# A decoder layer's softmax denominators: the last 128-column piece of every head pair moves from VectorE and GpSimd to TensorE

## The chip, the cores and the metric

The kernel runs on one core of a Trainium2 chip. Its figure is the device time of one execution in microseconds: 3463.84 us, the median of three runs (3463.18 to 3467.03). The engines of the core are TensorE (PE in the rows; its weight loads are PEld), VectorE (DVE), ScalarE (ACT), GpSimd (POOL) and SyncE (SP, which issues the DMAs). They run side by side, each one its own instructions in order, and wait for one another on semaphores.

## The reference

The input x (2 x 1024 x 128) is normalised, and two branches are added to it. One is a gated recurrence followed by attention with 16 heads of 8. The other is a decoder of four layers. It takes most of the time, and the change lies in it:

```
for l in range(4):
    h = rms(x) ; q, k, v = h@wq, h@wk, h@wv      # 16 query heads, 4 key/value heads of 64
    q, k = rope(q), rope(k)
    scores = q k^T / 8, causal
    attn = softmax(scores)                       # exp(score - shift) / sum over the keys
    x = clip(x + (attn v) @ wo)
    x = clip(x + moe(rms(x)))                    # 8 experts, the best 2 of them weighted
```

What matters here is the softmax's sum over the keys, one for each query and head. The keys lie on the 128 partitions, so the sum has two stages: blocks of 128 keys are added to each other element by element, and one product with a matrix of ones then adds over the partitions.

## The kernel before

A layer is one block of the program: an attention part, then the experts. The attention part goes over 32 pairs (PAIRS): two batches, two halves of 512 queries (qc), two key heads' groups and four query heads for each; a pair is two heads, at i = 0 and i = 1. A pair has one step per block of 128 keys (STEPS): the pairs with qc = 0 have 3 steps, those with qc = 1 have 7, 160 in a layer. The last step of each pair is a double one (is_double). It takes the last two key blocks at once: the first counts for the last 256 queries, the second, because of the causal mask, for the last 128 only. products(s) lists the two: (0, 256, 0) and (1, 384, 384), which are the block, the first query and the column in the tile.

What a step s does, by engine:

- TensorE: score(s) (lines 1219 and 1229) forms the scores of the step; mix(s - 2) (line 1249) multiplies the probabilities of two steps ago with the values; around them stand "units" (tensor_unit): projections (line 745), coarse scores of a later pair (line 765), the turned maxima (line 806), the output product (line 787) and the denominators (line 801).
- ScalarE: exponentials(s) (line 1128) writes e^score into prob_sum[h % 3] for the first key block of pair h, and into probs[s % 5] for the others.
- GpSimd: mask(s) (line 1038) zeroes the triangle above the diagonal; sines (lines 522 and 525) are a part of the rotation; add(s - 2) (line 1050) adds probs into prob_sum for head i = 1; store (line 1057) multiplies the mixed values by the reciprocals.
- VectorE: add(s - 2) (line 917) adds probs into prob_sum for head i = 0; then come the units: maxima of the coarse scores (lines 563 and 565), the rest of the rotation (lines 515 and 545).

In a double step each of the two add functions issues two instructions: 128 x 256 for the first block and 128 x 128 for the second. Elsewhere it issues one, 128 x 512 or 128 x 384.

The unit "denominators" of pair h stands at step last_step(h) + 4 (DEN_LAG). Its two products of ones with prob_sum (line 801) wait for s_add_v and s_add_p, the counts of both engines' additions up to the pair's last step. ScalarE turns the sums into reciprocals (lines 659 and 661), which GpSimd's store waits for. Where units stand is fixed when the program is built, by schedule() with due steps and weights (wanted, weight_of); it looks neither at the additions nor at a unit's number of products. Of the last pair, 31, the denominators stand behind the first product of the experts (PE_LATE).

A probs tile is written again five steps later. Before that, ScalarE waits for the mix and for both engines' additions of that step. VectorE's first two gated products of the experts (line 960) write into the same room as probs[0] and probs[1], and wait for the end of GpSimd's additions.

Of the kernel before, what the change touches and what calls it, by code (L numbers as in the profile page):

```python
# [113 lines left out]

def adds_until(s):

    return sum(len(products(k)) for k in range(s + 1) if STEPS[k][1] > 0)


def last_step(h):  # L120
# [610 lines left out]
def tensor_unit(pe, m, plan, n):  # L731
# [48 lines left out]
    elif kind == "output":  # L780

        bq, piece = unit[1:3]
        per = SPAN_PAIRS // OUTPUT_PIECES
        pe.wait_ge(m.s_load_wo, 16)
        pe.wait_ge(m.s_stored, bq * SPAN_PAIRS + (piece + 1) * per)
        for k in range(piece * per, (piece + 1) * per):
            mm = pe.matmul(to[:, :], m.wo[:, k, :], mixed_of(m, bq * SPAN_PAIRS + k), start=(k == 0),
                           stop=(k == SPAN_PAIRS - 1))
        mm.then_inc(m.s_unit, 1)
    elif kind == "return":  # L790
        pe.wait_ge(m.s_wo, unit[1] + 1)
        for i in range(4):
            mm = pe.transpose(to[:, i * P:(i + 1) * P], m.outT[:, i * P:(i + 1) * P], m.ident[:, :])
        mm.then_inc(m.s_unit, 1)
    elif kind == "denominators":

        h = unit[1]
        pe.wait_ge(m.s_add_v, adds_until(last_step(h)))
        pe.wait_ge(m.s_add_p, adds_until(last_step(h)))
        for i in range(2):  # L800
            mm = pe.matmul(to[i * HD:(i + 1) * HD, :], m.ones[:, :], m.prob_sum[h % 3][:, i, :], start=True, stop=True)
        mm.then_inc(m.s_unit, 1)
    else:
        h = unit[1]
        pe.wait_ge(m.s_max, 2 * plan.ordinal("coarse", n))
        mm = pe.transpose(to[0:8, 0:P], m.maxima[h % 2][:, :, :], m.ident[:, :])
        mm.then_inc(m.s_unit, 1)
# [64 lines left out]
def layer_block(nc, m, d, layer):  # L872
# [8 lines left out]
    with nc.Block() as block:  # L881
# [25 lines left out]
        def _(dve):  # L907
            def add(s):
# [1 line left out]
                h, kt = STEPS[s]  # L910
                dve.wait_ge(m.s_masked if is_diagonal(s) else m.s_probs, masks_until(s) if is_diagonal(s) else s + 1)
                dve.wait_ge(m.s_pv, s - kt + 1)
                for x, q0, column in products(s):
                    if kt > 1:
                        dve.wait_ge(m.s_add_v, adds_until(s - 1) + x)
                    to = m.prob_sum[h % 3][:, 0, q0:]
                    dve.tensor_tensor(to, to, m.probs[s % PROBS][:, 0, column:column + HALF - q0], ALU.add).then_inc(m.s_add_v, 1)  # L917

            picks = [Picks(dve, m, b) for b in range(BATCH)]
            for s in range(STEP_COUNT + ADD_LAG):  # L920
# [31 lines left out]
            def gated(i):  # L952
                dve.wait_ge(m.s_silu, i + 1)
                dve.wait_ge(m.s_up, i + 1)
                if i >= 2:
                    dve.wait_ge(m.s_down_unit, i - 1)
                else:
                    dve.wait_ge(m.s_pv, STEP_COUNT)
                    dve.wait_ge(m.s_add_p, adds_until(STEP_COUNT - 1))
                dve.tensor_tensor(m.act_in[i % 2][:, :], m.up_bank[:, :], m.silu[i % 2][:, :], ALU.mult).then_inc(m.s_gated, 1)  # L960

            def weigh(n):
# [67 lines left out]
        def _(pool):  # L1030
# [10 lines left out]
            def add(s):  # L1041
# [1 line left out]
                h, kt = STEPS[s]  # L1043
                pool.wait_ge(m.s_masked if is_diagonal(s) else m.s_probs, masks_until(s) if is_diagonal(s) else s + 1)
                pool.wait_ge(m.s_pv, s - kt + 1)
                for x, q0, column in products(s):
                    if kt > 1:
                        pool.wait_ge(m.s_add_p, adds_until(s - 1) + x)
                    to = m.prob_sum[h % 3][:, 1, q0:]
                    pool.tensor_tensor(to, to, m.probs[s % PROBS][:, 1, column:column + HALF - q0], ALU.add).then_inc(m.s_add_p, 1)  # L1050

            def store(h):

# [46 lines left out]
        def _(act):  # L1100
# [12 lines left out]
            def exponentials(s):  # L1113
# [8 lines left out]
                else:  # L1122
                    to = m.probs[s % PROBS]
                    if s >= PROBS:
                        act.wait_ge(m.s_pv, s - PROBS + 1)
                        act.wait_ge(m.s_add_v, adds_until(s - PROBS))
                        act.wait_ge(m.s_add_p, adds_until(s - PROBS))
                act.activation(to[:, :, q0:HALF], scores[:, :].rearrange("p (k q) -> p k q", k=2)[:, :, q0:HALF],  # L1128
                               ACT.Exp, scale=1.0 / math.sqrt(HD)).then_inc(m.s_probs, 1)

# [957 lines left out]
```

## Time and profile before

| | |
|---|---|
| median of three runs | 3463.84 us (3463.18 to 3467.03) |
| the profiled execution, own time | 3460.29 us |
| its span, first to last instruction | 3458.6 us |
| mean granted TensorE clock | 0.956 |
| attention part of the second layer | about 1281 to 1825 us of the span |

The span is that of one execution taken by the profiler. Busy times are of that one execution. A matmul's end is modelled, so that its row is longer than its share of the engine: the distance between starts tells more. In rows of the timeline several instructions of one line and form are merged (x4), and a bracket tells how long the engine had been idle before and what ended it. A float32 matmul of the program appears as two records, so the two products of a denominators unit are x4.

### The profile page before, as it was taken

How to read it: one execution, taken by the hardware profiler on the slowest of the kernel's cores; microseconds unless marked ns; L12 is line 12 of the kernel's file. 1: busy time of each engine (PE TensorE's matmuls, PEld its weight loads, DVE VectorE, ACT ScalarE, POOL GpSimd, SP SyncE). 2: the span in 40 equal slices, each digit the busy share in tenths (PEclk: the TensorE clock that was granted, in tenths of full speed). 3: DMA queues.
4: the chain of work that ended last, by engine and by line, in shares of the span. 5: the costliest groups of instructions: out<-in, count | busy, mean ns of one | idle time of the engine just before them, and what ended most of it. 6: DMA issues, size and time to landing. Idle time of an engine off the chain costs nothing. (4 is left out here: it accounts for less than half of the span.)

```text
span 3458.6 us, 52182 instructions
## 1 busy us (share of the span) xinstructions
PE 3008.2 (87%) x17704; PEld 1627.1 (47%) x17704; DVE 2326.5 (67%) x4702; ACT 1646.2 (48%) x2175; POOL 1675.4 (48%) x1746
## 2 busy tenths in 40 slices
PE   5777866988989998999988989899889898989898
PEld 2223223444445864444447744444458544444477
DVE  6436335886886558877875667868856688777654
ACT  4774863444545335455543344455443344454431
POOL 0000005677755228677662256776642376776521
PEclk9998987999999999999999999999999999999999
DMA  2000012001000111001000120010001200100011
GB/s 57 2 11 1 3 26 55 17 20 25 17 12 19 41 54 26 15 22 30 7 16 28 41 53 16 20 28 14 10 19 46 56 17 17 32 20 10 4 33 48
DMA packets 87078, 85.36 MB, mean 25 GB/s; under 512 B 17824, under 2 KB 64032, under 8 KB 86816
## 3 DMA queue, kind: packets, MB, share of 16 engines
q1 hardware_dynamic: 86816, 82.02, 9.2%
q8 instruction: 145, 2.38, 0.3%
q14 instruction: 117, 0.96, 0.1%
HBM read 36.35 MB, written 2.10 MB: 11 GB/s over the span
## 5 line engine op out<-in xcount | busy, mean ns | idle before, releaser
L1128 ACT ACTIVATE probs<-banks 128x1024 f32<-128x1024 f32 (+1 forms) x512 | 496.2, 969 | 508.6 <-PE banks L1229 494.1
L1050 POOL TENSOR_TENSOR prob_sum<-prob_sum,probs 128x512 f32<-128x512 f32 (+3 forms) x640 | 679.2, 1061 | 27.6 <-POOL prob_sum L1050 17.3
L917 DVE TENSOR_TENSOR prob_sum<-prob_sum,probs 128x512 f32<-128x512 f32 (+3 forms) x640 | 577.5, 903 | 132.0 <-POOL probs L1038 59.9
L1249 PE MATMUL banks<-probs,values 128*64 128x512 f32 (+3 forms) x2560 | 508.1, 493 | 0.0
L563 DVE TENSOR_REDUCE earlier<-banks 128x1 f32<-128x512 f32 x512 | 328.0, 681 | 131.0 <-PE banks L765 130.4
L1057 POOL TENSOR_TENSOR mixed<-mixed,recip 128x512 f32<-128x512 f32 x128 | 169.9, 1327 | 446.3 <-ACT recip L661 446.3
L765 PE MATMUL banks<-k_hi,q_hi 64*128 64x512 f32 (+3 forms) x1536 | 321.8, 415 | 64.2 <-DVE maxima L565 17.8
L565 DVE CUSTOM_DVE_ANT_0 unused<-banks,causal 128x128 f32<-128x128 f32 (+3 forms) x512 | 229.4, 484 | 168.0 <-PE banks L765 159.3
L522 POOL TENSOR_TENSOR swapped<-swapped,sin 128x512 f32<-128x512 f32 x160 | 222.2, 1389 | 209.3 <-DMA swapped<-raw 209.2
L1219 PE MATMUL banks<-q_hi,k_hi 64*128 64x512 f32 (+2 forms) x1536 | 289.8, 400 | 38.8 <-PEq L436 15.2
L960 DVE TENSOR_TENSOR probs<-banks,mixed 128x1024 f32<-128x1024 f32 x128 | 156.7, 1224 | 243.0 <-ACT mixed L1153 114.8
L1038 POOL TENSOR_SCALAR_AFFINE_SELECT probs<-probs 128x256 f32<-128x256 f32 x448 | 246.0, 562 | 149.5 <-ACT probs L1128 144.4
L765 PEld LDWEIGHTS banks<-k_hi,q_hi 64*128 64x128 f32 x1536 | 151.0, 190 | 354.4 <-issue 205.0
L1153 ACT ACTIVATE mixed<-banks 128x1024 f32<-128x1024 f32 x128 | 131.5, 1027 | 373.5 <-PE banks L1269 373.2
L565 DVE CUSTOM_DVE_ANT_0 unused<-banks,causal,earlier 128x128 f32<-128x128 f32 (+3 forms) x512 | 260.6, 545 | 58.4 <-PE banks L765 42.8
L1249 PEld LDWEIGHTS banks<-probs,values 128*64 128x64 f32 x2560 | 151.3, 138 | 226.3 <-issue 171.4
L1219 PEld LDWEIGHTS banks<-q_hi,k_hi 64*128 64x128 f32 x1536 | 141.4, 189 | 236.9 <-issue 146.9
L1219 PE MATMUL banks<-q_hi,k_lo 64*128 64x512 f32 (+2 forms) x1536 | 252.7, 350 | 0.0
L1304 PEld LDWEIGHTS banks<-wd,probs 128*128 128x128 f32 x2048 | 245.4, 191 | 14.0 <-issue 6.1
L1219 PE MATMUL banks<-q_lo,k_hi 64*128 64x512 f32 (+2 forms) x1536 | 251.9, 350 | 0.0
L1229 PE MATMUL banks<-shift,shift_one 64*128 64x512 f32 (+1 forms) x1280 | 251.0, 385 | 0.0
L1304 PE MATMUL banks<-wd,probs 128*128 128x128 f32 x2048 | 250.6, 276 | 0.0
(184 smaller groups left out, 5053.9 us busy)
## 6 DMA issues: line engine op xcount, KB each, us to landing
swapped<-raw SPq DMA_DIRECT2D x640, 64.0 KB, 2.0
wgu<-in_wg_dram SPq DMA_DIRECT2D x64, 128.0 KB, 2.1
wgu<-in_wu_dram SPq DMA_DIRECT2D x64, 128.0 KB, 2.3
wd<-in_wd_dram SPq DMA_DIRECT2D x64, 128.0 KB, 2.3
shift<-maxrow SPq DMA_DIRECT2D x256, 2.0 KB
wq<-in_wq_pairs_dram SPq DMA_DIRECT2D x4, 512.0 KB, 3.6
wo<-in_wo_pairs_dram SPq DMA_DIRECT2D x4, 512.0 KB, 3.6
mixed<-in_x_dram SPq DMA_DIRECT2D x2, 512.0 KB, 5.0
```

Source lines behind the costliest of these rows:

```text
L522: pool.tensor_tensor(to, to, m.sin[:, rope_positions(plan.ropes[r])], ALU.mult).then_inc(m.s_sin, 1)
L563: dve.reduce_max(m.earlier[:, i, qb:qb + 1], bank[:, 0:HALF], AX.X).then_inc(m.s_max, 1)
L565: dve.tensor_tensor_reduce(out=m.unused[i][:, 0:keys], in0=bank[:, 0:keys], in1=m.causal[:, HALF - keys:HALF], scale=1.0, scalar=m.earlier ...
L765: mm = pe.matmul(m.bank[plan.banks[n][i]][:, 0:keys], m.q_hi[q_slot(h)][rows, qb * P:(qb + 1) * P], m.k_hi[k_slot(kh)][rows, gp, 0:keys], ...
L917: dve.tensor_tensor(to, to, m.probs[s % PROBS][:, 0, column:column + HALF - q0], ALU.add).then_inc(m.s_add_v, 1)
L1038: pool.affine_select(out=part, in_=part, compare_op=ALU.is_ge, fill=0.0, base=0, pattern=[[0, 2], [1, P]], channel_multiplier=-1).then_inc ...
L1050: pool.tensor_tensor(to, to, m.probs[s % PROBS][:, 1, column:column + HALF - q0], ALU.add).then_inc(m.s_add_p, 1)
L1128: act.activation(to[:, :, q0:HALF], scores[:, :].rearrange("p (k q) -> p k q", k=2)[:, :, q0:HALF], ACT.Exp, scale=1.0 / math.sqrt(HD)).th ...
L1219: pe.matmul(scores[:, i * HALF + column:i * HALF + column + HALF - q0], stationary[rows, gp, t % 4 * P:(t % 4 + 1) * P], moving[rows, q0:H ...
L1229: mm = pe.matmul(to, m.shift_one[rows, :], shift, start=False, stop=True, skip_group_check=True)
L1249: mm = pe.matmul(heads[i * HD:(i + 1) * HD, q0:HALF], m.values[k_slot(kh)][:, (kt + x) % 4, g * HD:(g + 1) * HD], probs[:, i, column:colum ...
L1304: mm = pe.matmul(m.down_bank[:, tt * C:(tt + 1) * C], m.act_in[i % 2][:, tt * P:(tt + 1) * P], m.wd[:, n % WRING, f, :], start=(f == 0 and ...
```

## The change

In a double step VectorE and GpSimd add only the first block (128 x 256). The second block (128 x 128) is not added to prob_sum any more. The denominators unit gets two more products instead: ones with the 128 columns of the probs tile of the pair's last step, added in PSUM to columns 384 to 511 of the first two. With that go four waits: the unit also waits for the mask of the last step (s_masked); ScalarE, before it writes over a probs tile of a last step, waits for that pair's denominators unit (s_unit); VectorE's first two gated products wait for the denominators of the last pair; and adds_until counts one addition a step.

```diff
@@ def adds_until(s)
-    return sum(len(products(k)) for k in range(s + 1) if STEPS[k][1] > 0)
+    return sum(STEPS[k][1] > 0 for k in range(s + 1))
@@ def tensor_unit, kind "denominators"
         pe.wait_ge(m.s_add_v, adds_until(last_step(h)))
         pe.wait_ge(m.s_add_p, adds_until(last_step(h)))
+        pe.wait_ge(m.s_masked, masks_until(last_step(h)))
         for i in range(2):
-            mm = pe.matmul(to[i * HD:(i + 1) * HD, :], m.ones[:, :], m.prob_sum[h % 3][:, i, :], start=True, stop=True)
+            pe.matmul(to[i * HD:(i + 1) * HD, :], m.ones[:, :], m.prob_sum[h % 3][:, i, :], start=True, stop=False)
+
+        _, q0, column = products(last_step(h))[1]
+        for i in range(2):
+            mm = pe.matmul(to[i * HD:(i + 1) * HD, q0:HALF], m.ones[:, :], m.probs[last_step(h) % PROBS][:, i, column:column + HALF - q0],
+                           start=False, stop=True)
         mm.then_inc(m.s_unit, 1)
@@ VectorE's add(s); GpSimd's is changed alike
-                for x, q0, column in products(s):
-                    if kt > 1:
-                        dve.wait_ge(m.s_add_v, adds_until(s - 1) + x)
-                    to = m.prob_sum[h % 3][:, 0, q0:]
-                    dve.tensor_tensor(to, to, m.probs[s % PROBS][:, 0, column:column + HALF - q0], ALU.add).then_inc(m.s_add_v, 1)
+                _, q0, column = products(s)[0]
+                if kt > 1:
+                    dve.wait_ge(m.s_add_v, adds_until(s - 1))
+                to = m.prob_sum[h % 3][:, 0, q0:]
+                dve.tensor_tensor(to, to, m.probs[s % PROBS][:, 0, column:column + HALF - q0], ALU.add).then_inc(m.s_add_v, 1)
@@ VectorE, gated(i), i below 2
                     dve.wait_ge(m.s_add_p, adds_until(STEP_COUNT - 1))
+                    dve.wait_ge(m.s_unit, place["denominators", LAYER_PAIRS - 1] + 1)
@@ ScalarE, exponentials(s), s >= PROBS
                         act.wait_ge(m.s_add_p, adds_until(s - PROBS))
+                        if s - PROBS in LAST_STEPS:
+                            act.wait_ge(m.s_unit, place["denominators", STEPS[s - PROBS][0]] + 1)
```

On TensorE, around the denominators of the second pair of a layer (tiles prob_sum1 and ones), the rows before are:

```order
L1229 MATMUL banks<-shift0,shift_one 128x512 x2
L806 MATMUL banks<-ident,maxima0 8x128
L801 MATMUL banks<-prob_sum1,ones 64x512 x2
L1249 MATMUL banks<-probs2,values0 64x384 x2
L765 MATMUL banks<-k_hi0,q_hi0 128x128 x2
```

and now:

```order
L1238 MATMUL banks<-shift0,shift_one 128x512 x2
L812 MATMUL banks<-ident,maxima0 8x128
L802 MATMUL banks<-prob_sum1,ones 64x512 x2
L806 MATMUL banks<-probs0,ones 64x128 x2
L1258 MATMUL banks<-probs2,values0 64x384 x2
L765 MATMUL banks<-k_hi0,q_hi0 128x128 x2
```

Two products of 128 columns stand between the old two and the mix behind them; nothing else has moved on TensorE, here or anywhere (line numbers are a few higher).

On VectorE, at the additions of the same pair's last step (L565 rows are the maxima of coarse scores), the rows before are:

```order
L917 TENSOR_TENSOR prob_sum1<-prob_sum1,probs0 128x256
L917 TENSOR_TENSOR prob_sum1<-prob_sum1,probs0 128x128
L565 ISA unused0,maxima0<-banks,causal 128x256
L565 ISA maxima0 128x1
L565 ISA unused1,maxima0<-banks,causal 128x256
```

and now:

```order
L923 TENSOR_TENSOR prob_sum1<-prob_sum1,probs0 128x256
L565 ISA unused0,maxima0<-banks,causal 128x256
L565 ISA maxima0 128x1
L565 ISA unused1,maxima0<-banks,causal 128x256
```

The second addition is gone, and the maxima follow the first. On GpSimd, at the additions of the pair after that (AFFINE_SELECT is the mask), the rows before are:

```order
L1038 AFFINE_SELECT probs0<-probs0 128x2x128
L1050 TENSOR_TENSOR prob_sum2<-prob_sum2,probs3 128x256
L1050 TENSOR_TENSOR prob_sum2<-prob_sum2,probs3 128x128
L1038 AFFINE_SELECT probs1<-probs1 128x2x128 x2
L522 TENSOR_TENSOR swapped0<-swapped0,sin 128x512
```

and now:

```order
L1045 AFFINE_SELECT probs0<-probs0 128x2x128
L1057 TENSOR_TENSOR prob_sum2<-prob_sum2,probs3 128x256
L1045 AFFINE_SELECT probs1<-probs1 128x2x128 x2
L522 TENSOR_TENSOR swapped0<-swapped0,sin 128x512
```

The masks of the next double step and the rotation follow the one addition that is left. Each engine changes in this way 128 times, once for each pair of each layer.

## Rows read from the trace of the kernel before

**Rows 1.** The page: busy us (share of the span) and instructions of each engine.
```profile
PE 3008.2 (87%) x17704; PEld 1627.1 (47%) x17704; DVE 2326.5 (67%) x4702; ACT 1646.2 (48%) x2175; POOL 1675.4 (48%) x1746
```

**Rows 2.** Busy times in a stretch, second layer's attention; the columns are named in the row.
```profile
core 0: us, PE busy (x) PEld busy (x) DVE busy (x) ACT busy (x) POOL busy (x), PEclk, DMA share, GB/s
1281.00:1825.00 544.00, 493.54 (x2957) 234.49 (x2956) 415.11 (x859) 265.62 (x376) 374.75 (x391) 0.97 0.10 24
```

**Rows 3.** TensorE's waits and one of VectorE's, same layer: total us, times, longest.
```profile
PE banks L806 <- DVE maxima L565: 20.6, 11, 7.0
PE banks L801 <- POOL prob_sum L1050: 5.5, 7, 1.9
PE banks L765 <- DVE maxima L565: 3.9, 6, 1.5
PE banks L806 <- DVE earlier L563: 3.6, 2, 2.7
PE banks L801 <- DVE earlier L563: 2.1, 1, 2.1
PE banks L765 <- DVE earlier L563: 1.5, 2, 0.9
...
DVE unused L565 <- PE banks L765: 45.8, 33, 6.4
```

**Rows 4.** Instruction groups, same layer: busy us, mean ns, idle before.
```profile
L917 DVE TENSOR_TENSOR prob_sum<-prob_sum,probs 128x128 f32<-128x128 f32 x32 | 25.2, 786 | 1.1
L1050 POOL TENSOR_TENSOR prob_sum<-prob_sum,probs 128x128 f32<-128x128 f32 x32 | 16.8, 526 | 2.5
```

**Rows 5.** Line 917 in two short stretches: shortest, median and longest ns.
```profile
L917 DVE TENSOR_TENSOR prob_sum<-prob_sum,probs x2: 291/356/420, 1343.1 to 1343.5; 128x256 f32<-128x256 f32 x1, 128x128 f32<-128x128 f32 x1
...
L917 DVE TENSOR_TENSOR prob_sum<-prob_sum,probs x2: 1246/1370/1495, 1767.7 to 1769.2; 128x256 f32<-128x256 f32 x1, 128x128 f32<-128x128 f32 x1
```

**Rows 6.** Timeline, TensorE: start us, us; 128-column products of a mix.
```profile
1600.71 0.39 PE L1249 MATMUL banks<-probs,values 128*64 128x128 f32 x4
...
1600.82 0.28 PE L1249 MATMUL banks<-probs,values 128*64 128x128 f32 x2
1601.03 0.39 PE L765 MATMUL banks<-k_hi,q_hi 64*128 64x256 f32 x2
```

**Rows 7.** Timeline, TensorE: a denominators unit and what follows.
```profile
1605.90 1.08 PE L801 MATMUL banks<-prob_sum,ones 128*64 128x512 f32 x4
1606.81 0.81 PE L1249 MATMUL banks<-probs,values 128*64 128x384 f32 x4
```

**Rows 8.** Timeline: denominators that wait for GpSimd's additions.
```profile
1305.73 1.08 PE L801 MATMUL banks<-prob_sum,ones 128*64 128x512 f32 x4 [1.45 <-POOL prob_sum L1050]
...
1319.44 2.05 POOL L1050 TENSOR_TENSOR prob_sum<-prob_sum,probs 128x256 f32<-128x256 f32 x2
...
1321.64 1.08 PE L801 MATMUL banks<-prob_sum,ones 128*64 128x512 f32 x4 [0.77 <-POOL prob_sum L1050]
```

**Rows 9.** Timeline: a TensorE wait for maxima behind both of VectorE's additions.
```profile
1767.72 2.77 DVE L917 TENSOR_TENSOR prob_sum<-prob_sum,probs 128x256 f32<-128x256 f32 x2
1770.42 0.47 DVE L565 CUSTOM_DVE_ANT_0 unused<-banks,causal,earlier 128x256 f32<-128x256 f32 x1
...
1771.00 0.44 PE L765 MATMUL banks<-k_hi,q_hi 64*128 64x384 f32 x2 [1.46 <-DVE maxima L565]
...
1769.01 1.33 POOL L525 TENSOR_TENSOR rotated<-rotated,swapped 128x512 f32<-128x512 f32 x1
1770.30 1.31 POOL L1050 TENSOR_TENSOR prob_sum<-prob_sum,probs 128x256 f32<-128x256 f32 x2
```

**Rows 10.** Timeline: a TensorE wait for maxima with no 128-column addition ahead.
```profile
1483.76 1.28 DVE L563 TENSOR_REDUCE earlier<-banks 128x1 f32<-128x512 f32 x2
1484.96 0.95 DVE L917 TENSOR_TENSOR prob_sum<-prob_sum,probs 128x512 f32<-128x512 f32 x1
1485.84 0.74 DVE L565 CUSTOM_DVE_ANT_0 unused<-banks,causal,earlier 128x512 f32<-128x512 f32 x1
...
1487.40 0.27 PE L806 MATMUL banks<-ident,maxima 128*8 128x128 f32 x1 [1.97 <-DVE maxima L565]
```

**Rows 11.** Timeline: the last pair's denominators among the experts' first products.
```profile
1826.60 1.08 PE L801 MATMUL banks<-prob_sum,ones 128*64 128x512 f32 x4 [0.27 <-POOL prob_sum L1050]
...
1827.73 1.22 DVE L960 TENSOR_TENSOR probs<-banks,mixed 128x1024 f32<-128x1024 f32 x1 [2.56 <-ACT mixed L1153]
1827.75 0.73 PE L1269 MATMUL banks<-k_hi,q_hi 128*128 128x512 f32 x2
...
1829.24 0.62 PE L1269 MATMUL banks<-k_hi,q_hi 128*128 128x512 f32 x2
```

More of the change, by code:

```diff
@@ L1045, in add @@
                 pool.wait_ge(m.s_pv, s - kt + 1)
[L1046 to L1050, printed above, removed]
+                _, q0, column = products(s)[0]
+                if kt > 1:
+                    pool.wait_ge(m.s_add_p, adds_until(s - 1))
+                to = m.prob_sum[h % 3][:, 1, q0:]
+                pool.tensor_tensor(to, to, m.probs[s % PROBS][:, 1, column:column + HALF - q0], ALU.add).then_inc(m.s_add_p, 1)
             def store(h):
```

## The prediction, made before the changed kernel had run

> **What bounds the kernel now.** I read the page first. TensorE is busy 87% of the span, VectorE 67%, GpSimd and ScalarE 48% each [rows 1]. That makes TensorE the likeliest limit, but a mean over stages doesn't tell what a change to three engines is worth. So I took the busy times of one attention part, the second layer's, 544 us of the span [rows 2]; the four layers follow the same order. TensorE works for 494 us of it and stands for 50; VectorE is busy 415, GpSimd 375. The third view was the waits of TensorE in that stretch [rows 3]. VectorE ends 22 of the listed waits, 31.7 us together, nearly all where the turned maxima (L806) or a coarse product (L765) need a maximum that VectorE has yet to form. GpSimd ends 7 more, 5.5 us, all at the denominators. So TensorE sets the pace for nine tenths, and in the last tenth one of the two engines from which the change takes work does. The fourth view was the timeline around those waits, to see whether an addition of 128 columns stands in the unbroken run of work ahead of them.
>
> **What goes: relief on GpSimd.** The change takes 32 additions of 128 x 128 a layer from it, 0.53 us each, and 0.08 us of pause before each (2.5 us over 32) [rows 4]: 0.61 us a pair. At the denominators the whole piece counts, since it is the last thing waited for: at 1321.64 TensorE has stood 0.77 us for the second of two additions, which together took 2.05 us from 1319.44 [rows 8]. The first such wait of the layer is 1.45 us [rows 8], the last 0.27 [rows 11]. Of the seven, four are longer than 0.61 us, and the other three come to 0.8 us together. That gives 4 x 0.61 + 0.8 = 3.2 us. Some of these additions took 0.8 to 0.9 us rather than 0.53, and one earlier piece delays the run that ends in the longest wait; with both it would be 4.6. I take 4.0 us a layer.
>
> **What goes: relief on VectorE.** Also 32 additions a layer, 0.79 us each by the mean [rows 4], but what one is worth is open: free of disturbance it takes 0.29 us, and at 1769.2, with GpSimd's rotation (L525) beside it, 1.25 [rows 5, 9]. That long one stands in a run that TensorE waits for: two additions, 2.77 us, then the maxima, then a wait of 1.46 us at 1771.00 [rows 9]. Does the held time go with the piece, or does the next instruction inherit it? The next one reads scores from PSUM and only the causal mask from SBUF, and such maxima hardly vary (0.47 us beside GpSimd's addition at 1770.42 [rows 9]), so I let all of it go. Followed back, 7 of the layer's waits on VectorE have a 128-column piece in the run ahead; the others, like the 1.97 us at 1487.40, have a 512-column addition or none [rows 10]. Taking for each of the seven the shorter of wait and piece (two free pieces of 0.21 us as they are paced, two cut off at 0.3 by a short wait, three of 0.9 to 1.2) gives 4.2 us a layer. By the shortest piece alone it would be 7 x 0.29 = 2.0. I take 4.0.
>
> The GPSIMD Engine Reference of the Trainium skill (Key points) says that GpSimd shares its SBUF interfaces with VectorE, with contention when a VectorE instruction has two SBUF inputs. By that the maxima (one input in PSUM) can't inherit the held time, and 4.2 stands; without it 2.0 would. Rows 5 and 9 agree with the page.
>
> **What comes: TensorE.** Two more products of 128 columns a pair. The trace has the same form in the double step's mix: two products are four records, of which the last two start 0.11 us behind the first two [rows 6], so 0.21 us for both if they run on at that pace. They stand between two float32 groups, as the denominators did: 0.91 us from their start to the mix [rows 7], which I expect to become 1.12. The upper bound is in rows 6 too: the last two records need 0.21 us, not 0.11, before a product of another kind starts, so 0.32 us a pair. Not every unit costs this. Where TensorE soon stands anyway for work that VectorE had begun before, the 0.21 us goes into the wait. Going back from the end of the stretch, each wait to what ended it, I pass 25 of the 32 units. So 25 x 0.21 = 5.3 us a layer; from all 32 at 0.32 it would be 10.2, from 18 at 0.21 3.8.
>
> The TensorE page of the Trainium skill (TensorE: Matmul & The Clock Gate, Back-to-back issue gap) gives 81 ns a matmul for 128 columns in a stream with weight loads. Four records would then be 0.32 us, and the four layers' cost 32 us instead of 21, which is an estimate from that page. The mix in rows 6 keeps 0.11 us for two records, so here the trace disagrees with the page.
>
> **The four new waits.** The denominators' wait for the mask is free: the additions they wait for had waited for it. ScalarE's wait before it writes over a last step's tile is free too: it comes five steps later, the unit stands four steps later, and the scores that ScalarE needs come behind it on TensorE. VectorE's first gated product ran at 1827.73, and the next product that needs it starts on TensorE at 1829.24, with 0.3 us to spare after its 1.22 [rows 11]; the unit before it gets 0.21 longer but loses up to 0.27 of wait. At worst 0.2 us a layer. The counts of additions only follow.
>
> **The sum.** Relief 4.0 + 4.0 = 8.0 us a layer, 32 us in all; TensorE's price 21. Two corrections. What is next late behind a shortened wait: another maximum or the other engine's addition is often close, and takes, I guess, a fifth of the relief, 6 us. And there are 128 fewer additions on each side that hold the other engine's additions, rotations and stores: 5 to 7% of those instructions on each side, worth perhaps 4 us on the path. So -32 + 21 + 6 - 4 = -9 us. Against the profiled execution's 3460.3 that is 3451; the median of the runs shown stands 3.5 us (0.1%) above that execution, so I forecast 3455 as a median.
>
> **The rivals.**
>
> Relief and price cancel. For it: both are estimates of 20 to 30 us, and the relief depends on 14 waits a layer. If only two thirds of the 32 us arrives and nothing comes from the held instructions, the result is -21 + 21 = 0, 3464. Against it: the longest of the waits (1.9 and 7.0 us [rows 3]) leave room for whole pieces.
>
> TensorE is the bound and gives back more than it gets: slower. One mechanism: at the maxima, what TensorE waits for hangs on its own coarse products, whose results VectorE takes up at once; the added products push those back by as much as VectorE gains. Then only GpSimd's part counts, 3.2 x 4 = 13 us, and all 32 units are on the path: 128 x 0.21 = 27. The result is +14, 3478. It decides once less than about two thirds of the relief on VectorE arrives. For it: TensorE's 91% in rows 2, and 45.8 us in which VectorE, before its maxima, waited for TensorE [rows 3]. Against it: runs of VectorE without a pause, as in rows 9.
>
> The small products are dearer, by the switch that rows 6 show, or as the skill's page has it: 25 x 4 x 0.32 = 32 instead of 21 us. With everything else as forecast, +2, 3466. The mix's own pace in rows 6 speaks against it.
>
> **How the numbers follow.** Forecast 0.46; cancel 0.24; slower 0.22; dearer products 0.08. A measurement of this kernel can tell about 0.2%, 7 us, from no change, so faster 0.46, same 0.24 + 0.08 = 0.32, slower 0.22. The range: with no correction for what is next late, GpSimd's 4.6 and VectorE's 4.2 us, and 8 us from held instructions, the relief is 43 us, the price with 18 units 15, so -28 at the extreme; the other end is the second rival with some units at 0.32 us, about +20. I leave a tenth out on each side: 3439 to 3475. The forecast's own range is 3444 to 3460.
>
> **What would show it.** In the new profile: 512 more matmul records on TensorE, and 128 fewer additions on each of VectorE and GpSimd, with the 128 x 128 form gone. From the start of a denominators unit to the next product, 1.12 us where it was 0.91; near 1.23 would speak for the dearer products. TensorE's wait for GpSimd at the denominators falls from 5.5 us a layer to 2 or less, and the waits on VectorE from 32 to about 28. The attention part of a layer shrinks by 2 us. It is wrong if the waits on VectorE stay as long as they are, or if the part gets longer while TensorE's idle time falls, which is the second rival.

## The result, and the profile after

The changed kernel takes 3438.10 us (median of 4 runs, 3430.86 to 3445.60) where the kernel before takes 3463.98 in the runs beside it. The ratio is 0.9921 with a 95% interval of 0.9901 to 0.9942, so 20 to 34 us less. A second series gave 0.9933 (0.9920 to 0.9947). The forecast was 3455, 9 us less, with a range from 3439: the direction was right, the size was a third of what came, and the time lies just outside the range. The profiled execution of the changed kernel took 3430.86 us.

Busy time first, the page's row for the whole kernel, against [rows 1]:

```profile
PE 3020.1 (88%) x18216; PEld 1655.8 (48%) x18216; DVE 2217.5 (65%) x4574; ACT 1649.3 (48%) x2175; POOL 1613.5 (47%) x1618
```

TensorE has 512 more matmuls; VectorE and GpSimd have 128 instructions less each. VectorE lost 109 us of busy time and GpSimd 62, while TensorE gained 12 and the span lost 30: the kernel got shorter while its busiest engine got more to do.

The same attention part as in [rows 2], the second layer's, which has moved to an earlier place. The columns are those of [rows 2]:

```profile
1270.00:1808.00 538.00, 495.52 (x3083) 241.04 (x3081) 388.09 (x827) 266.92 (x376) 360.02 (x361) 0.97 0.10 24
```

It is 6 us shorter. TensorE is busy 2 us longer and stands still for 42.5 us instead of 50.5. Counted from the first to the last exponential of each layer, the four attention parts went from 541.5, 538.9, 539.1 and 542.0 us to 534.6, 532.6, 533.9 and 537.0: 23.4 us in all. Of the other 6.5 us between the two spans, 3.6 lie ahead of the decoder's first layer, in code that the change doesn't touch. A part of this one execution's lead is therefore scatter, and the ratio above is the better measure.

TensorE's waits in that part, against [rows 3] (total us, times, longest):

```profile
PE banks L812 <- DVE maxima L565: 19.4, 9, 7.0
PE banks L812 <- DVE earlier L563: 4.4, 2, 2.7
PE banks L802 <- DVE maxima L565: 2.7, 2, 2.2
...
PE banks L765 <- DVE earlier L563: 1.5, 2, 0.9
...
PE banks L802 <- DVE earlier L563: 1.3, 1, 1.3
...
PE banks L802 <- POOL prob_sum L1057: 0.9, 2, 0.6
PE banks L765 <- DVE maxima L565: 0.9, 3, 0.4
```

The turned maxima are now line 812 and the denominators 802. Seven waits of 5.5 us for GpSimd's additions have become two of 0.9. The coarse products (L765) waited 3.9 us for maxima and wait 0.9. The big item, the turned maxima, hardly moved: 20.6 to 19.4 where VectorE's L565 ends the wait, 3.6 to 4.4 where L563 does, and the longest wait is still 7.0 us. Two waits at the denominators that GpSimd used to end last are now ended by VectorE, the first of them at 2.24 us where it was 1.45.

TensorE's price at a unit, to be laid beside [rows 7] (start us, us):

```profile
1318.90 1.08 PE L802 MATMUL banks<-prob_sum,ones 128*64 128x512 f32 x4
1319.81 0.39 PE L806 MATMUL banks<-probs,ones 128*64 128x128 f32 x4
1320.02 0.81 PE L1258 MATMUL banks<-probs,values 128*64 128x384 f32 x4
1320.77 0.38 PE L765 MATMUL banks<-k_hi,q_hi 64*128 64x256 f32 x2
```

From the start of the unit to the mix it is 1.12 us where it was 0.91. By the single records behind such rows it is 1.128 and 0.909 (these are also the medians of all 128 units), so one pair of small products costs 0.219 us, 28.0 us over 128 units.

The place of [rows 9], where VectorE's two additions had taken 2.77 us ahead of a wait of 1.46, on VectorE, GpSimd and TensorE:

```profile
1750.66 1.53 DVE L515 TENSOR_TENSOR rotated<-raw,cos 128x512 f32<-128x512 f32 x1
1752.11 0.41 DVE L923 TENSOR_TENSOR prob_sum<-prob_sum,probs 128x256 f32<-128x256 f32 x1
1752.44 0.47 DVE L565 CUSTOM_DVE_ANT_0 unused<-banks,causal,earlier 128x256 f32<-128x256 f32 x1
```

```profile
1752.33 1.34 POOL L525 TENSOR_TENSOR rotated<-rotated,swapped 128x512 f32<-128x512 f32 x1 [0.69 <-DVE rotated L515]
```

```profile
1752.67 0.40 PE L1238 MATMUL banks<-shift,shift_one 64*128 64x512 f32 x2
1753.02 0.44 PE L765 MATMUL banks<-k_hi,q_hi 64*128 64x384 f32 x2
```

The 128-column addition is gone, and the 256-column one in front of it took 0.41 us instead of 1.50: for 0.22 us GpSimd stood, since its rotation (L525) waited for VectorE's. The two queues have slid against each other. The coarse product follows without a pause of TensorE; only its weight load, which overlaps the product ahead, had stood 0.36 us for the maxima.

### The profile page after: what moved, and what is told of

Read it like the earlier page. It is cut to its first block and busy times, and to the rows that moved or that the text cites. A ratio compares the mean times of both kernels' runs of the same rounds, so it can differ in the third digit from the quotient of the medians.

```text
span 3428.7 us, 53078 instructions
## 1 busy us (share of the span) xinstructions
PE 3020.1 (88%) x18216; PEld 1655.8 (48%) x18216; DVE 2217.5 (65%) x4574; ACT 1649.3 (48%) x2175; POOL 1613.5 (47%) x1618
## 5 line engine op out<-in xcount | busy, mean ns | idle before, releaser
L1057 POOL TENSOR_TENSOR prob_sum<-prob_sum,probs 128x512 f32<-128x512 f32 (+2 forms) x512 | 612.0, 1195 | 17.7 <-POOL prob_sum L1057 17.6
L923 DVE TENSOR_TENSOR prob_sum<-prob_sum,probs 128x512 f32<-128x512 f32 (+2 forms) x512 | 461.0, 900 | 142.0 <-PE banks L1258 70.3
L563 DVE TENSOR_REDUCE earlier<-banks 128x1 f32<-128x512 f32 x512 | 328.2, 681 | 155.0 <-PE banks L765 154.9
L765 PE MATMUL banks<-k_hi,q_hi 64*128 64x512 f32 (+3 forms) x1536 | 319.5, 412 | 41.0 <-ACT q_hi L538 13.3
L565 DVE CUSTOM_DVE_ANT_0 unused<-banks,causal 128x128 f32<-128x128 f32 (+3 forms) x512 | 229.8, 486 | 192.1 <-PE banks L765 184.6
L1045 POOL TENSOR_SCALAR_AFFINE_SELECT probs<-probs 128x256 f32<-128x256 f32 x448 | 255.3, 583 | 152.3 <-ACT probs L1137 147.1
L565 DVE CUSTOM_DVE_ANT_0 unused<-banks,causal,earlier 128x128 f32<-128x128 f32 (+3 forms) x512 | 260.8, 546 | 75.4 <-PE banks L765 61.0
L765 PEld LDWEIGHTS banks<-k_hi,q_hi 64*128 64x128 f32 x1536 | 150.2, 190 | 314.5 <-issue 186.3
L525 POOL TENSOR_TENSOR rotated<-rotated,swapped 128x512 f32<-128x512 f32 x160 | 225.5, 1409 | 34.9 <-DVE rotated L515 23.9
```

What stands on the lines that cost most here:

```text
L525: pool.tensor_tensor(m.rotated[r % ROPES][:, :], m.rotated[r % ROPES][:, :], to, ALU.add).then_inc(m.s_rotated, 1)
L563: dve.reduce_max(m.earlier[:, i, qb:qb + 1], bank[:, 0:HALF], AX.X).then_inc(m.s_max, 1)
L565: dve.tensor_tensor_reduce(out=m.unused[i][:, 0:keys], in0=bank[:, 0:keys], in1=m.causal[:, HALF - keys:HALF], scale=1.0, scalar=m.earlier ...
L765: mm = pe.matmul(m.bank[plan.banks[n][i]][:, 0:keys], m.q_hi[q_slot(h)][rows, qb * P:(qb + 1) * P], m.k_hi[k_slot(kh)][rows, gp, 0:keys], ...
L1045: pool.affine_select(out=part, in_=part, compare_op=ALU.is_ge, fill=0.0, base=0, pattern=[[0, 2], [1, P]], channel_multiplier=-1).then_inc ...
```

## Experiments: the two halves of the sum

The forecast was a small difference between two large terms, so the first question is which of them was off. Every ratio below is to the kernel before on the same chip, from 4 to 12 runs of each kernel, with its 95% interval in brackets. The differences in microseconds are ratio less one, times about 3462; an interval of 0.0013 to each side is 4.5 us.

**Products without relief.** The kernel before, with two more products of 128 columns ahead of each denominators unit and all additions kept. The results of these products are written over by the ones that follow.

```diff
+            pe.matmul(to[i * HD:(i + 1) * HD, HALF - P:HALF], m.ones[:, :], m.prob_sum[h % 3][:, i, HALF - P:HALF], start=True, stop=True)
+        for i in range(2):
             mm = pe.matmul(to[i * HD:(i + 1) * HD, :], m.ones[:, :], m.prob_sum[h % 3][:, i, :], start=True, stop=True)
```

> The kernel before, with two more products of 128 columns in every denominators unit and all additions kept (the two write the same 128 columns again that the old products then write). This is TensorE's price alone. Price as forecast (25 of 32 units a layer on the path, 0.21 us each): +21 us, 3485. Rival, the price is mostly hidden in waits that VectorE and GpSimd end anyway: +5 to +10 us, 3469 to 3474. The unit takes 1.12 to 1.13 us from its start to the next product in either case.

Measured: 3485.10 us, ratio 1.0070 (1.0057 to 1.0083), +24 us. The step forecast +21.

**Relief without products.** The changed kernel without its two small products, so that the second block is left out of the sums:

```diff
-        for i in range(2):
-            mm = pe.matmul(to[i * HD:(i + 1) * HD, q0:HALF], m.ones[:, :], m.probs[last_step(h) % PROBS][:, i, column:column + HALF - q0],
-                           start=False, stop=True)
```

> The changed kernel without the two new products: the second key block of each double step is left out of the denominators, which changes what is computed. This is the relief alone. If the relief is as large as forecast (32 us and some for held instructions), the time is 3464 - 32 = 3432, which is hardly under the changed kernel's 3438, and the price is hidden. If the relief is larger (price of 21 on top of the 26 us gained), 3464 - 47 = 3417.

Measured: 3415.17 us, 0.9866 (0.9851 to 0.9882), -46 us. The prediction's terms for this kernel are -32, +6 and -4, together -30. The two experiments add up to -22, and the changed kernel measured -27 and -23: the split holds, and it was the relief that was mis-sized, by 16 us.

**One engine's piece at a time, with its product.** VectorE's addition of head 0 moved, GpSimd's kept, and the reverse (lines of the first; the second has `(1,)`):

```diff
+        for i in (0,):
+            mm = pe.matmul(to[i * HD:(i + 1) * HD, q0:HALF], m.ones[:, :], m.probs[last_step(h) % PROBS][:, i, column:column + HALF - q0],
+                           start=False, stop=True)
```

> Only VectorE's piece (head i = 0) goes to TensorE, with one new product; GpSimd keeps both of its additions. As forecast: VectorE's relief is 16 us, half of the price is 10, so -6 us, 3458. Rival, the gain is VectorE's, since its piece takes 0.79 us and the waits it ends are longest: -20 us, 3444. Rival, the gain is GpSimd's: +5 us or no change, 3464 to 3469.

> Only GpSimd's piece (head i = 1) goes to TensorE, with one new product; VectorE keeps both of its additions. As forecast: GpSimd's relief is 16 us, half of the price is 10, so -6 us, 3458. Rival, the gain is GpSimd's, since its run is unbroken at the change from long to short pairs and its piece is what the denominators wait for: -20 us, 3444. Rival, the gain is VectorE's: no change, 3464 to 3469. If the two halves add up, this and the other half together give the changed kernel's -26.

Measured: VectorE's half 3470.91 us, 1.0032 (1.0019 to 1.0044), +11; GpSimd's half 3473.72, 1.0033 (1.0021 to 1.0045), +11. Neither figure was among those expected. Each half alone makes the kernel slower, though together they make it 23 to 27 us faster. That can't be additive in halves, and there are two reasons to look for: one product may cost more than half of two, and the relief of one engine may be worth little while the other keeps its piece. Each got its own runs.

**A lone product.** As the first experiment, but for head 0 only:

```diff
+        pe.matmul(to[0:HD, HALF - P:HALF], m.ones[:, :], m.prob_sum[h % 3][:, 0, HALF - P:HALF], start=True, stop=True)
         for i in range(2):
```

> The kernel before with one more product of 128 columns, for head i = 0 alone, in each denominators unit, all additions kept. If the two products of a pair run side by side in the two halves of the array, as the records of the halves suggest (a lone one 0.218 us, the two together 0.219), this costs what two cost: +24 us. If each has a price of its own, +12.

Measured: 3487.59 us, 1.0071 (1.0058 to 1.0084), +25: the same as two. The timeline of TensorE shows it at one place, first with the lone product, then with the pair:

```profile
1338.07 0.32 PE L800 MATMUL banks<-prob_sum,ones 128*64 128x128 f32 x1
1338.09 0.64 PE L802 MATMUL banks<-prob_sum,ones 128*64 128x512 f32 x1
1338.23 0.27 PE L800 MATMUL banks<-prob_sum,ones 128*64 128x128 f32 x1
1338.34 1.02 PE L802 MATMUL banks<-prob_sum,ones 128*64 128x512 f32 x3
1339.00 1.01 PE L1250 MATMUL banks<-probs,values 128*64 128x384 f32 x4
1339.94 0.39 PE L765 MATMUL banks<-k_hi,q_hi 64*128 64x256 f32 x2
```

```profile
1337.60 0.44 PE L801 MATMUL banks<-prob_sum,ones 128*64 128x128 f32 x4
1337.87 1.03 PE L803 MATMUL banks<-prob_sum,ones 128*64 128x512 f32 x4
1338.73 0.81 PE L1251 MATMUL banks<-probs,values 128*64 128x384 f32 x4
1339.48 0.39 PE L765 MATMUL banks<-k_hi,q_hi 64*128 64x256 f32 x2
```

From the first row's start to the coarse product (L765) it is 1.87 us with one product and 1.88 with two; the same stretch of the kernel before took 1.65 (1330.65 to 1332.30). Head 0 goes to output rows 0 to 63 and head 1 to rows 64 to 127. A 512-column record, which I take for the other head's, starts 0.02 us behind the lone product, and the lone one's second record only after that. The two heads' products run beside each other (in the second fence x4 stands for both), and a lone one takes the time all the same.

**One engine's piece at a time, without a product.** The relief of a single engine, with no price (its piece is left out of the sums):

```diff
-                for x, q0, column in products(s):
...
+                _, q0, column = products(s)[0]
```

The lines are those of VectorE's queue in the first kernel and of GpSimd's in the second; the other engine keeps its loop.

> VectorE's piece is left out of its denominators (which changes what is computed), GpSimd keeps both additions, and TensorE gets no new product. VectorE's relief by itself. With the measured price of a lone product (records show 0.22 us, as much as for two) the earlier half gives 24 - 10 = 14 us of relief: -14 us. If the two engines' reliefs simply add up to the 46 us of both, and this one is the larger by its 0.79 us against 0.61, then -26 us.

> GpSimd's piece is left out of its denominators (which changes what is computed), VectorE keeps both additions, TensorE gets no new product: GpSimd's relief by itself. If the reliefs add up, the 46 us of both less VectorE's 10 leave 36: -36 us. If they are worth more together than apart, the half with a product (+11.5, of which about 24 are the price) leaves 13: -13 us, and VectorE's piece lasts 0.9 us as it did there.

Measured: VectorE's piece gone 3451.75 us, 0.9971 (0.9960 to 0.9982), -10; GpSimd's gone 3440.44, 0.9933 (0.9921 to 0.9944), -23. VectorE's came out a little under the lower of its two expectations, GpSimd's between its two. Their sum is -33, both together gave -46, so there is an excess of 13 us; with the three intervals put together it is known to about 8. VectorE's piece is worth 10 us while GpSimd's stays and 23 once it has gone.

TensorE's waits tell a part of why. These rows are of the whole kernel. First the kernel before:

```profile
PE banks L806 <- DVE maxima L565: 93.6, 48, 7.0
...
PE banks L801 <- POOL prob_sum L1050: 24.0, 27, 3.0
...
PE banks L765 <- DVE maxima L565: 17.8, 30, 1.5
```

Only VectorE's piece gone: GpSimd's additions now end slightly more waiting than before.

```profile
PE banks L813 <- DVE maxima L570: 92.2, 46, 7.0
...
PE banks L807 <- POOL prob_sum L1058: 25.1, 21, 2.1
```

Only GpSimd's piece gone: its waits are nearly over, and a part of them comes back as longer waits for maxima, and a new row for them at the denominators.

```profile
PE banks L813 <- DVE maxima L570: 98.4, 51, 7.0
...
PE banks L770 <- DVE maxima L570: 16.6, 28, 1.3
...
PE banks L807 <- DVE maxima L570: 6.4, 4, 2.3
PE banks L807 <- POOL prob_sum L1058: 3.6, 4, 0.9
```

Both pieces gone, the second experiment:

```profile
PE banks L808 <- DVE maxima L565: 89.2, 43, 7.0
...
PE banks L765 <- DVE maxima L565: 6.6, 20, 0.6
PE banks L802 <- DVE maxima L565: 4.8, 4, 2.2
PE banks L802 <- POOL prob_sum L1053: 3.6, 6, 0.7
```

Added up over the four attention parts, waits ended by VectorE and by GpSimd come to 130 and 30 us before; 125 and 31 with only VectorE's piece gone; 137 and 11 with only GpSimd's; 122 and 11 with both. Together that is 5 and 12 us less for one piece, 28 for both, an excess of 11.

One place shows the exchange, the same denominators unit in the second layer. The kernel before first, then the one with only VectorE's piece gone:

```profile
1373.01 1.08 PE L801 MATMUL banks<-prob_sum,ones 128*64 128x512 f32 x4 [0.38 <-POOL prob_sum L1050]
```

```profile
1367.79 1.08 PE L807 MATMUL banks<-prob_sum,ones 128*64 128x512 f32 x4 [2.10 <-POOL prob_sum L1058]
```

In all four layers this wait for GpSimd goes from 0.4 to between 2.0 and 2.1 us: VectorE's relief is spent there on waiting for GpSimd. With both pieces gone no wait for GpSimd is left there, and 1.3 us for VectorE. At the unit that waited 0.62 us at 1546.92 it is 1.2 us in all four layers with VectorE's piece gone. Such places are not the whole excess: over all parts the waits for GpSimd rise by 1 us only, since others that GpSimd ended are now ended by VectorE.

## Experiments: was VectorE's price the held time?

The prediction took the whole duration of VectorE's addition as recoverable, 0.79 us by the mean instead of the 0.29 that it takes undisturbed, and argued that the held time goes with the piece. Two runs test this. In both, VectorE keeps an instruction of the same 128 columns, but one that reads a single SBUF tile and writes one column. The first is otherwise the kernel before; the second also leaves GpSimd's piece out.

```diff
+                    if x:
+                        dve.reduce_max(m.spare[:, :], m.probs[s % PROBS][:, 0, column:column + HALF - q0], AX.X).then_inc(m.s_add_v, 1)
+                        continue
```

> The kernel before, but VectorE's 128-column piece is replaced by a maximum over the same 128 columns of one SBUF tile (the piece is left out of VectorE's sums, which changes what is computed); GpSimd keeps both additions, no new product. If what the piece costs is being held while GpSimd works, this gives nearly all of VectorE's relief: within 4 us of the run without the piece. If the instruction as such is what costs, only half of it. In the trace the new instruction takes about 0.2 us and never more than 0.3.

> As e5_one_input, and GpSimd's piece is left out too. Against the relief of both pieces (-46 us) it has one short VectorE instruction more in each pair. If holding is the cost: -38 to -46 us. If the instruction as such costs: about -30.

Measured: the first 3450.78 us, 0.9963 (0.9950 to 0.9977), -13; the second 3423.61, 0.9888 (0.9873 to 0.9903), -39. How long the instruction took in all 128 cases of the first (shortest, median and longest ns):

```profile
L918 DVE TENSOR_REDUCE spare<-probs x128: 285/286/290, 564.0 to 3272.4; 128x1 f32<-128x128 f32 x128
```

It was never held, at the same places where the two-input addition took 0.79 us on average. And the gain of 13 us can't be told from the 10 us of having no instruction there. So what the piece cost was the held time, as the prediction had it. With the piece left out altogether VectorE's busy time fell from 2326.5 to 2229.7 us, 97 of the 102 us that its 128 pieces took, so in sum hardly anything was handed on to other instructions. Beside GpSimd's relief the same step brings 23 to 39, 16 us; taking out the last 0.29 us as well leads to 46, 7 more. These runs also temper the excess of 13 us: 13 and 23 alone against 39 together leave 3 us, which is nothing within the noise.

The GPSIMD Engine Reference of the Trainium skill (Key points) says that GpSimd and VectorE share SBUF interfaces, with contention when a VectorE instruction has two SBUF inputs. The runs agree: 285 to 290 ns with one input, 794 ns on average with two.

The reduction also writes one column where the addition writes 128, but that is not the reason: the maxima of L565 at 512 columns, which write 512 columns to SBUF and read only the mask as a wide SBUF input, took 736 to 753 ns in all 128 cases in which they also take in an earlier maximum, in the kernel before. One input is no guarantee either. L606, which reads one SBUF tile of 64 columns and two constants, took 195 ns in 12 of its 16 cases there and 0.29 us in the other four, each beside the end of a GpSimd mask.

Is the holder GpSimd's own 128-column addition? Then VectorE's would run freer once that has gone. The group of VectorE's addition, in the run with only GpSimd's piece gone and in the one with GpSimd's half moved (busy us, mean ns, idle before), against 794 in the kernel before:

```profile
L924 DVE TENSOR_TENSOR prob_sum<-prob_sum,probs 128x128 f32<-128x128 f32 x128 | 107.0, 836 | 4.4
```

```profile
L928 DVE TENSOR_TENSOR prob_sum<-prob_sum,probs 128x128 f32<-128x128 f32 x128 | 115.1, 899 | 4.4
```

It runs no freer, and the trace before says why: of the 101.6 us of VectorE's 128-column additions only 0.3 lie beside GpSimd's of the same size, but 33 beside its 384-column additions, 31 beside the two halves of the rotation and 14 beside its stores. GpSimd's piece was hardly ever the holder. Its going helps VectorE elsewhere: VectorE's 384-column additions fell from 1043 to 913 ns on average (17 us), while its 128-column and 256-column ones took 10 us longer, and its busy time came down by 11 us in all.

## Experiments: where in the layer

**The changed kernel again**, unaltered, beside the next runs:

> The changed kernel once more, beside the kernels of the same set: -26 us against the kernel before, within its interval of -20 to -34.

Measured: 3441.31 us, 0.9933 (0.9920 to 0.9947), -23.

**Only the short pairs or only the long ones** (the pairs of the first or of the second 512 queries; `== 1` in the second kernel):

```diff
+def is_moved(h):
+
+    return PAIRS[h][1] == 0
...
+    return products(s)[:1] if is_moved(STEPS[s][0]) else products(s)
...
-                for x, q0, column in products(s):
+                for x, q0, column in added(s):
```

> The change for the 16 short pairs of a layer (qc = 0) alone. In the profiles the short stretches gained 1.7 and 4.8 us a layer and the long ones nothing. If the place where the relief falls decides, this gives all of the gain and saves half of the price where it brought nothing: -26 us or better, 3435 or less. If relief travels (a run that VectorE ends in a long stretch passes its lateness on), only -13 us.

> The change for the 16 long pairs of a layer (qc = 1) alone. If the place decides: no gain there, so 0 to +5 us. If relief is spread evenly: -13 us.

Measured: short 3443.06 us, 0.9940 (0.9926 to 0.9953), -21; long 3467.17, 1.0012 (1.0001 to 1.0023), +4. The gain is in the short pairs. The short ones were expected at -26 or at -13 and came between; the two sum to -17, which the intervals don't tell from -23. In the trace of the changed kernel the second batch's short pairs go from 90.1 to 85.4 us a layer, the first batch's from 91.2 to 90.2, and the long ones stay where they were (187.5 to 187.0, 171.7 to 171.9). A short pair has three steps, so a last step with its pieces comes every third step; a long one has seven.

**More of it.** If the pieces are so dear in the short pairs, the 256-column piece of the last step may be worth moving too. For the short pairs, then for all:

```diff
+def added(s):
+
+    return [] if is_double(s) and is_whole(STEPS[s][0]) else products(s)[:1]
...
+        rest = products(last_step(h))[0 if is_whole(h) else 1:]
```

> The changed kernel, and for short pairs the first block of the last step (256 columns) goes to TensorE too, so that VectorE and GpSimd add nothing in that step. Price 64 x 0.43 = 28 us more on TensorE; relief 64 x 0.75 us on VectorE and 64 x 0.80 on GpSimd. If relief is worth in the short stretches what it was for the small pieces (46 us of relief for 102 and 68 us of work, about a quarter), it brings 25: no change against the changed kernel. If the short stretches hold most of the relief's worth (0.4 of the work), it brings 40, so 12 us faster than the changed kernel.

> The last step's additions of all pairs go to TensorE, both blocks. Against the version that does so for short pairs alone (-28 us) the 64 long pairs cost 64 x 0.43 = 28 us more on TensorE. In the long stretches the small pieces brought about as much as they cost (relief of a quarter of the work removed), so 64 x (0.75 + 0.80) = 99 us of work brings 25: the same as that version within 5 us. If nothing is gained there, it is 28 us slower than that, no change against the kernel before.

Measured: short pairs 3434.96 us, 0.9924 (0.9907 to 0.9941), -26; all pairs 3443.52, 0.9945 (0.9931 to 0.9959), -19. The first has the lowest median of its series, but its interval covers the changed kernel's 0.9933, so it is not shown to be better. By the medians the long pairs' larger piece costs TensorE more than the engines give back, but these intervals touch too.

## Why the prediction was wrong, step by step

**TensorE's price: right.** Forecast 0.21 us a pair, 25 of 32 pairs on the path, 21 us. Measured 0.219 us and 24 us of 28.0, with an interval of 20 to 29 us; that is 28 of 32 pairs, not told from 25. The rival of dearer products is out: it wanted 1.23 us at the unit and 0.32 us a pair, and the trace shows 1.128 and 0.219. The Trainium skill's page TensorE: Matmul & The Clock Gate (Back-to-back issue gap) gives 81 ns a matmul, from which 0.32 us a pair was estimated; the trace disagrees with that.

**The sum of the relief: the step that failed.** Forecast 32 us less 6 plus 4, 30 in all; measured 46. The term that failed is the 6 us taken off for what is next late. The parts came to 10 us for VectorE while the other piece stays and 23 for GpSimd, where 16 and 16 were forecast; that their sum, 33, is nearly the forecast 32 is luck. GpSimd's came out larger since the waits that its additions end nearly vanished (24.0 to 3.6 us over the kernel), where the prediction had credited most of them with 0.61 us at most. I worked out each part as if the other engine stood still, added them, and took off a fifth for what is next late. But what is next late behind one engine's piece is in part the other engine's work, as at 1367.79, and the change takes pieces from both. Taken together they were worth 13 us more than their sum by the runs that leave VectorE's piece out, and 3 us more by those that put the one-input instruction in its place. By the former the correction had the wrong sign; by the latter there was nothing to take off that the noise would let one see. Why VectorE's piece brings so much less while GpSimd's stays is only in part shown.

The range was cut too close as well. Its lower end was 3439, though the prediction's own extreme, -28 us with a relief of 43 and a price of 15, lies at 3436. The measured relief of 46 was beyond even that extreme; only the price of 24 us instead of 15 kept the time so near the range.

**One wait in the list was miscounted.** The 7.0 us wait for maxima stays at 6.97 us. I had counted a 128-column piece ahead of it in full. VectorE's queue ahead of that wait, before and after:

```profile
1739.59 1.69 DVE L917 TENSOR_TENSOR prob_sum<-prob_sum,probs 128x256 f32<-128x256 f32 x2
1748.11 0.96 DVE L917 TENSOR_TENSOR prob_sum<-prob_sum,probs 128x512 f32<-128x512 f32 x1
```

```profile
1723.46 0.41 DVE L923 TENSOR_TENSOR prob_sum<-prob_sum,probs 128x256 f32<-128x256 f32 x1
1725.21 1.29 DVE L563 TENSOR_REDUCE earlier<-banks 128x1 f32<-128x512 f32 x2 [0.33 <-PE banks L765]
1731.41 1.76 DVE L923 TENSOR_TENSOR prob_sum<-prob_sum,probs 128x512 f32<-128x512 f32 x1
```

The additions took 1.28 us less, but then VectorE stood 0.33 us for a coarse product of TensorE, and a later addition, now beside a GpSimd store and addition, took 1.76 us instead of 0.96. Here the held time did not go with the piece; a later addition got it. So VectorE's part was also not what [rows 3] made of it: the gain lay less in the long waits for turned maxima (20.6 to 19.4 us in the second layer) than in the short ones at coarse products (3.9 to 0.9) and at the denominators. The wait of 1.97 us in [rows 10], with no piece ahead, stayed at 1.74.

**The held time goes with the piece: right on the whole,** shown by the one-input runs and by VectorE's busy time, and wrong at the longest wait.

**Fewer held instructions, 4 us: not settled.** VectorE's 384-column additions fell from 1043 to 919 ns on average, 16 us of busy time, but its 256-column ones rose from 730 to 751 ns. The fall comes with GpSimd's piece (913 ns with only that gone, 1005 with only VectorE's). How much of this is on the path no run separates; whatever it is, it is inside the measured 10 and 23 us.

**The new waits are free: nothing speaks against it.** The experts' parts took 188.2, 187.7 and 188.7 us between the attention parts before and 187.8, 187.9 and 186.8 after. The wait of 0.27 us in [rows 11] is gone.

**The second rival, TensorE gives back more than it gets:** wrong for the kernel, about right for the long pairs alone, which came out at +4. The signs named ahead came as follows: 1.12 us at the unit, yes; GpSimd's waits at the denominators to 2 or less, yes (0.9); waits on VectorE from 32 to 28 us, less than half of it (30 in the same rows); the attention part shorter by 2 us, no: by 6.

**What stays open.** First, GpSimd's half with its product is +11 us, while -23 for its relief and +25 for a lone product make +2; 9 us are unexplained, hardly more than the noise of three ratios. A part is idle time: TensorE stood 191 us in the attention parts with the relief alone and 200 with the product beside it (209 before). Second, TensorE's clock. The idle time of TensorE in the four attention parts fell by 40 us (209 to 169) and the products added 28, which leaves 12 of the 23 us gained there; the rest is products that ran in less time. At one place, in three of the four layers, the trace shows it. In the kernel before TensorE waits 2.07 us, and behind it the granted clock is at 0.59 on average, between its levels of 1.2 and 2.4 GHz:

```profile
1635.70:1637.80 2.10, 0.03 (x3) 0.04 (x2) 2.03 (x5) 1.54 (x2) 2.02 (x4) 1.00 0.00 0
1637.80:1642.00 4.20, 4.20 (x14) 1.46 (x16) 2.05 (x5) 1.23 (x2) 2.37 (x5) 0.59 0.01 2
```

In the changed kernel the same wait is 0.42 us, and the clock stays up:

```profile
1620.00:1622.70 2.70, 2.28 (x17) 1.08 (x13) 2.56 (x9) 1.50 (x3) 2.62 (x4) 1.00 0.29 70
1622.70:1627.00 4.30, 4.28 (x27) 2.04 (x29) 4.16 (x8) 2.69 (x5) 2.77 (x5) 1.00 0.00 0
```

The unit at 1637.79 and what follows up to the turned maxima took 4.66 us; the unit at 1622.69, with its two products more, 3.44. A shorter wait there was paid back twice. But over all four attention parts the time at the lower clock, counted from the clock records, is 139 us before and 136 after, and 155, 152 and 142 in the products-only and relief-only runs and the second series. Over all kernels it goes from 98 us (the last experiment) to 188 (VectorE's half), one execution each. Between the kernel before and the changed one it differs by less than between two executions of the latter, so how many of the 23 us are the clock's I can't say.

## What to carry to other kernels

When two engines each hold one half of the same job and a third waits for whichever ends last, test the reliefs together: here -10 and -23 us alone, -46 together, and with its product each half was a loss of 11. Price an instruction that is held by another engine at its held duration, not its free one, and look whether a later instruction of the same kind on the way to the wait gets held in its place. And give the third engine both halves or none: here a second product beside the first cost nothing.

## What the runs showed that I had not expected

A single float32 product of 128 columns into 64 output rows cost as much as two into both halves: +25 us (1.0071) against +24 (1.0070) over 128 units, and 1.87 against 1.88 us at one place. A VectorE reduction with one SBUF input was never held by GpSimd, 285 to 290 ns in 128 cases, where the two-input addition over the same columns averaged 794; another one-input instruction, L606, was, by 0.1 us in 4 of 16 cases. And taking away GpSimd's 128-column addition did not free VectorE's (836 and 899 ns against 794), since the two had stood side by side for 0.3 of 101.6 us.
